# Transposes of queries and keys through a DMA queue instead of TensorE, in a fused attention and FFN layer

### What is the reference?

```python
q = hidden_states @ Wq; k = hidden_states @ Wk; v = hidden_states @ Wv; g = k
# 32 query heads, 8 key heads, each 128 wide
qs = softmax(q); ks_ = softmax(k); gs = log_sigmoid(g) / 16.0
o_lin = gla_scan(qs, ks_, v, gs)              # S = S*exp(g) + k v^T ; o = q S
y = sliding_window_attn(rope(q), rope(k), v)  # window of 64 keys back
o = (0.5 * y + 0.5 * o_lin) @ Wo
x = layernorm(x + o)
gate, up = x @ dequant(w_gate), x @ dequant(w_up)
x = layernorm(x + (silu(gate) * up) @ dequant(w_down))
```

### Which lines change?

The transposes leave TensorE's program, and the copies out of PSUM leave ScalarE's and VectorE's. SyncE issues a DMA transpose for each instead, from `sqr`, `qtr` and `ko` straight into the tiles that the matmuls read. `scores` and `weights_T` wait on those DMAs' semaphores, and several of their other waits are dropped or made once per half. SyncE's loads of `oT` move to ScalarE's queue, and the first loads of `xr` move into SyncE's loop.

```diff
-        def key_transposes(i):
...
-            for h in range(4):
-                mm = t.transpose(TBb[:, 512 + h * 128:512 + (h + 1) * 128],
-                                 sqr[i % 2][:, h * 128:(h + 1) * 128], ident[:])
-                if src is not None:
-                    mm = t.transpose(TBb[:, h * 128:(h + 1) * 128],
-                                     src[:, i % 8, h * 128:(h + 1) * 128], ident[:])
-            mm.then_inc(pe_KT, 1)
...
-        def q_transposes(i):
...
-            for h in range(4):
-                mm = t.transpose(TBb[:, 512 + h * 128:512 + (h + 1) * 128],
-                                 sqr[i % 2][:, h * 128:(h + 1) * 128], ident[:])
-            t.wait_ge(dv_q, n + 1)
-            for h in range(4):
-                mm = t.transpose(TBb[:, h * 128:(h + 1) * 128],
-                                 qtr[i % 2][:, h * 128:(h + 1) * 128], ident[:])
-            mm.then_inc(pe_T, 1)
...
         def scores(i):
             n, tt = QN[i], i % 8
-            t.wait_ge(dv_halo, col(i) // 4 + 1)
-            t.wait_ge(ac_G, 16 + 8 * (col(i) // 4 + 1))
-            if n:
-                t.wait_ge(dv_snm, n)
-                if n // 8 * 7 + tt - 1 > 0:
-                    t.wait_ge(dv_T, n // 8 * 7 + max(tt - 1, 0))
-            t.wait_ge(ac_qT, n + 1)
+            if n % 32 == 0:
+
+                t.wait_ge(dv_halo, col(i) // 4 + 1)
+                for k in K_LIST[16 + 8 * (n // 32) + 6:][:2]:
+                    t.wait_ge(d_sk[k % 2], keys_to(k, KT_LIST))
+                    t.wait_ge(d_ko[k % 2], keys_to(k, KT_LIST[2:]))
+                t.wait_ge(ac_G, 16 + 8 * (col(i) // 4 + 1))
+                if n:
+                    t.wait_ge(dv_snm, n)
+            if n and tt < 2:
+                t.wait_ge(dv_T, n // 8 * 7)
+
+            t.wait_ge(d_sqT[n % 2], 16 * (n // 2 + 1))
...
         def weights_T(i):
             n, tt, kv = QN[i], i % 8, col(i) % 4
-            t.wait_ge(ac_qT, n + 1)
-            if n:
-                t.wait_ge(dv_PT, n)
+            t.wait_ge(d_qT[n % 3], 16 * (n // 3 + 1))
+
...
-        def k_evac(i):
...
-        def q_evac(i):
-            n = QN[i]
-            a.wait_ge(pe_T, n + 1)
-            if n >= 2:
-                a.wait_ge(pe_S, n - 1)
-            a.activation(out=sqT[n % 2][:], in_=TBb[:, 512:1024], func=AF.Copy)
-            if n >= 3:
-                a.wait_ge(pe_O, n - 2)
-            a.activation(out=qT[n % 3][:], in_=TBb[:, 0:512], func=AF.Copy).then_inc(ac_qT, 1)
...
+            if kind(i - 1) == "K" and main(i - 1):
+                k = i - 1
+                y.wait_ge(dv_ko, KN[k] + 1)
+                if KN[k] == 24:
+                    y.wait_ge(pe_PB, 32)
+                y.dma_start_transpose(out=koT[:, :, k % 8 * 128:(k % 8 + 1) * 128],
+                                      in_=ko[:, k % 8, :]).then_inc(d_ko[k % 2], 16)
...
+            if i in KTN:
+
+                y.wait_ge(dv_sk, KTN[i] + 1)
+                if main(i):
+                    dst = skT[:, :, 64 + i % 8 * 128:64 + (i % 8 + 1) * 128]
+                    if KN[i] == 24:
+                        y.wait_ge(pe_S, 32)
+                        y.wait_ge(pe_PB, 32)
+                    y.dma_start_transpose(out=dst, in_=sqr[i % 2][:]).then_inc(d_sk[i % 2], 16)
+                else:
+                    y.dma_start_transpose(out=skTh[:, col(i) * 4:col(i) * 4 + 4, :],
+                                          in_=sqr[i % 2][64:128, :]).then_inc(d_sk[i % 2], 16)
+            if kind(i) == "Q":
+                n = QN[i]
+                y.wait_ge(dv_sq, n + 1)
+                if n >= 2:
+                    y.wait_ge(pe_S, n - 1)
+                y.dma_start_transpose(out=sqT[n % 2][:].rearrange("p (h t) -> p h t", h=4),
+                                      in_=sqr[i % 2][:]).then_inc(d_sqT[n % 2], 16)
+                y.wait_ge(dv_q, n + 1)
+                if n >= 3:
+                    y.wait_ge(pe_O, n - 2)
+                y.dma_start_transpose(out=qT[n % 3][:].rearrange("p (h t) -> p h t", h=4),
+                                      in_=qtr[i % 2][:]).then_inc(d_qT[n % 3], 16)
```

More of the change, by code:

```diff
@@ L223, in bank @@
         return ps[:, i, :]
-    TBb = ps[:, 2, :].bitcast(BF16)
     def row_bank(n):
@@ L239, in sem @@
         return es.enter_context(nc.semaphore(name))
-    pe_dense, pe_w, pe_G, pe_KT, pe_D = (sem(n) for n in ("pe_dense", "pe_w", "pe_G", "pe_KT", "pe_D"))
-    pe_T, pe_S, pe_PB, pe_VB, pe_O = (sem(n) for n in ("pe_T", "pe_S", "pe_PB", "pe_VB", "pe_O"))
+    pe_dense, pe_w, pe_G, pe_D = (sem(n) for n in ("pe_dense", "pe_w", "pe_G", "pe_D"))
+    pe_S, pe_PB, pe_VB, pe_O = (sem(n) for n in ("pe_S", "pe_PB", "pe_VB", "pe_O"))
     pe_x1, pe_gu, pe_dn, pe_wd = (sem(n) for n in ("pe_x1", "pe_gu", "pe_dn", "pe_wd"))
     dv_step, dv_bank, dv_nm, dv_ko, dv_sk = (sem(n) for n in ("dv_step", "dv_bank", "dv_nm", "dv_ko", "dv_sk"))
-    dv_skT, dv_halo, dv_Tp, dv_T, dv_snm = (sem(n) for n in ("dv_skT", "dv_halo", "dv_Tp", "dv_T", "dv_snm"))
+    dv_halo, dv_Tp, dv_T, dv_snm = (sem(n) for n in ("dv_halo", "dv_Tp", "dv_T", "dv_snm"))
+    d_sk, d_ko = [sem("d_sk0"), sem("d_sk1")], [sem("d_ko0"), sem("d_ko1")]
+    d_sqT, d_qT = [sem("d_sqT0"), sem("d_sqT1")], [sem(f"d_qT{i}") for i in range(3)]
     dv_sq, dv_q, dv_PT, dv_P = (sem(n) for n in ("dv_sq", "dv_q", "dv_PT", "dv_P"))
@@ L250, in build_program @@
     ac_step, ac_e, ac_l, ac_enG, ac_G = (sem(n) for n in ("ac_step", "ac_e", "ac_l", "ac_enG", "ac_G"))
-    ac_se, ac_qT, ac_PTp, ac_Sb = (sem(n) for n in ("ac_se", "ac_qT", "ac_PTp", "ac_Sb"))
+    ac_se, ac_PTp, ac_Sb = (sem(n) for n in ("ac_se", "ac_PTp", "ac_Sb"))
     ac_O, ac_sq, ac_row, ac_te, ac_sg, ac_x1, ac_sq2, ac_out = (
@@ L284, in col, with keys_to @@
         return GROUPS[i // 8][1]
+    def keys_to(i, tiles):
+        return 16 * sum(1 for k in tiles if k <= i and k % 2 == i % 2)
     def el_before(i):
@@ L374, in state_sum @@
             mm.then_inc(pe_D, 1)
-        def q_transposes(i):
-            n = QN[i]
-            t.wait_ge(dv_skT, 2 + 8 * (col(i) // 4 + 1))
-            if n:
-                t.wait_ge(ac_qT, n)
-            t.wait_ge(dv_sq, n + 1)
-            for h in range(4):
-                mm = t.transpose(TBb[:, 512 + h * 128:512 + (h + 1) * 128],
-                                 sqr[i % 2][:, h * 128:(h + 1) * 128], ident[:])
-            t.wait_ge(dv_q, n + 1)
-            for h in range(4):
-                mm = t.transpose(TBb[:, h * 128:(h + 1) * 128],
-                                 qtr[i % 2][:, h * 128:(h + 1) * 128], ident[:])
-            mm.then_inc(pe_T, 1)
         def scores(i):
             n, tt = QN[i], i % 8
-            t.wait_ge(dv_halo, col(i) // 4 + 1)
-            t.wait_ge(ac_G, 16 + 8 * (col(i) // 4 + 1))
-            if n:
-                t.wait_ge(dv_snm, n)
-                if n // 8 * 7 + tt - 1 > 0:
-                    t.wait_ge(dv_T, n // 8 * 7 + max(tt - 1, 0))
-            t.wait_ge(ac_qT, n + 1)
+            if n % 32 == 0:
[9 more added lines that the diff above has]
+            t.wait_ge(d_sqT[n % 2], 16 * (n // 2 + 1))
             for h in range(4):
@@ L416, in weights_T @@
             mm.then_inc(pe_PB, 1)
-            if n:
-                t.wait_ge(ac_PTp, n)
             for h in range(4):
@@ L450, in post @@
                 scores(i - 2)
-            for k in KT_LIST:
-                if KT_SLOT.get(k, k + 2) == i:
-                    key_transposes(k)
             for k in V_LIST[:16]:
@@ L459, in post @@
                     gsum(k)
-            if kind(i - 1) == "Q":
-                q_transposes(i - 1)
         for c in range(8):
@@ L603, in k_gate @@
                 if n >= 2:
-                    v.wait_ge(pe_KT, n - 1)
+                    v.wait_ge(d_sk[i % 2], keys_to(i, KT_LIST) - 16)
+                if KN[i] in (24, 25):
+                    v.wait_ge(d_sqT[i % 2], 16 * 16)
                 v.wait_ge(dv_nm, EN[i] + 1)
@@ L627, in k_norm @@
             ins.then_inc(dv_ko, 1)
-        def k_evac(i):
[L631 to L641, removed]
         def halo(kc):
-            v.wait_ge(dv_skT, 2)
+            for k in KT_LIST[:2]:
+                v.wait_ge(d_sk[k % 2], keys_to(k, KT_LIST))
             if kc:
@@ L720, in q_sum @@
             if n >= 2:
-                v.wait_ge(pe_T, n - 1)
+                v.wait_ge(d_sqT[n % 2], 16 * (n // 2))
+            if n % 32 < 2:
+                v.wait_ge(d_sk[i % 2], keys_to(i, KT_LIST))
             v.wait_ge(dv_nm, EN[i] + 1)
@@ L732, in q_norm @@
             v.wait_ge(ac_G, 16 + 8 * (col(i) // 4 + 1))
+            if n >= 2:
+                v.wait_ge(d_qT[(n - 2) % 3], 16 * ((n - 2) // 3 + 1))
             for h in range(4):
@@ L805, in dve_program @@
                 k_gate(i)
-            for k in KT_LIST:
-                if KT_SLOT.get(k, k + 2) == i:
-                    k_evac(k)
             for k in V_LIST[:16]:
@@ L1095, in q_slot @@
                 o_evac(i - 4)
-            if kind(i - 1) == "Q":
```

(24 more changed lines are left out.)

### What did one profiled run look like?

The page is one execution under the profiler, slowest core; times in us unless marked ns, Lnnn a source line. Parts: engine busy times, 40 slices in busy tenths (PEclk is TensorE's granted clock), DMA queues, the critical chain, the costliest instruction groups (busy, mean ns, idle before and its releaser), DMA issues.

```text
span 5281.2 us, 66042 instructions; the slowest of 8 cores (5241.0 to 5281.2 us)
## 1 busy us (share of the span) xinstructions
PE 5125.0 (97%) x24768; PEld 2363.2 (45%) x24768; DVE 2855.0 (54%) x3554; ACT 883.8 (17%) x2631; POOL 244.0 (5%) x344
## 2 busy tenths in 40 slices
PE   6999999998998999999999999999999999999998
PEld 2444544553444444444444444444444444444443
DVE  1344764772203799888998899889881000000001
ACT  2322552552114000000000000000000101120111
POOL 1000000000000000000000000000000000000000
PEclk9999999999999999999999999999999999999999
DMA  9554233346656132222222222222223545684545
GB/s 166 80 89 76 55 74 67 79 107 153 153 148 177 36 121 94 94 93 88 95 93 94 88 92 94 94 93 87 94 87 120 171 158 169 206 264 156 173 167 184
DMA packets 256616, 624.37 MB, mean 118 GB/s; under 512 B 36496, under 2 KB 89360, under 8 KB 250160
## 3 DMA queue, kind: packets, MB, share of 16 engines
q1 hardware_dynamic: 211440, 469.92, 26.1%
q0 software_dynamic: 44864, 150.23, 15.0%
HBM read 591.43 MB, written 153.68 MB: 141 GB/s over the span
## 4 chain that ended last, share of the span: by engine, by line
PE 89%; DMA 5%; another core or an unknown queue 2%; issue 1%; ACT 1%; DVE 1%; SPq 0%; POOL 0%; DVEq 0%; ACTq 0%; POOLq 0%
PE ps L522 45%; PE ps L527 22%; PE ps L311 19%; DMA ring<-wqkv 2%; DMA ring<-wo_t 1%; DMA wd<-wd_sp 1%; PE ps L302 1%; PE ps L401 0%; DMA xr<-x_res 0%; DMA ly<-y_sp 0%; SPq L1317 0%; PE ps L383 0%; ACT Pm L1068 0%; PE ps L387 0%
## 5 line engine op out<-in xcount | busy, mean ns | idle before, releaser
L522 PE MATMUL ps<-x1T,ws 128*128 128x512 bf16 x11008 | 2377.0, 379 | 0.0
L522 PEld LDWEIGHTS ps<-x1T,ws 128*128 128x128 bf16 x11008 | 1077.1, 98 | 1298.2 <-issue 0.6
L527 PE MATMUL ps<-wd,hb 128*128 128x512 bf16 x5504 | 1195.8, 381 | 13.2 <-DMA wd<-wd_sp 13.2
L527 PEld LDWEIGHTS ps<-wd,hb 128*128 128x128 bf16 x5504 | 540.1, 98 | 668.8 <-issue 24.6
L851 DVE TENSOR_TENSOR ws<-ws,ss 128x2048 bf16<-128x2048 int16 x344 | 765.7, 2286 | 8.8
L311 PE MATMUL ps<-ring,xt 128*128 128x512 bf16 x3072 | 680.9, 380 | 8.2 <-DMA ring<-wqkv 8.0
L990 DVE TENSOR_TENSOR yrow<-ps,X 128x512 f32<-128x512 f32 x64 | 40.0, 684 | 1124.0 <-PE ps L527 1124.0
L1193 ACT ACTIVATE SG<-ps 128x512 f32<-128x512 f32 x172 | 102.7, 597 | 2253.8 <-PE ps L522 2170.1
L311 PE MATMUL ps<-ring,oT 128*128 128x512 bf16 x2048 | 451.2, 383 | 25.5 <-DMA ring<-wo_t 12.9
L311 PEld LDWEIGHTS ps<-ring,xt 128*128 128x128 bf16 x3072 | 298.3, 98 | 365.8 <-issue 26.4
L842 DVE TENSOR_TENSOR ws<-ws 128x4096 int16<-128x4096 int16 x172 | 386.6, 2288 | 8.8
(11 more groups left out here) (122 smaller groups left out, 2320.5 us busy)
## 6 DMA issues: line engine op xcount, KB each, us to landing
wd<-wd_sp SPq DMA_DIRECT2D x160, 1024.0 KB, 5.0
wd_sp<-wst SPq DMA_DIRECT2D x32, 2752.0 KB, 8.9
ring<-wqkv POOLq DMA_DIRECT2D x128, 512.0 KB, 16.2
pk<-pk_t SPq DMA_DIRECT2D x86, 528.0 KB, 4.0
ring<-wo_t POOLq DMA_DIRECT2D x64, 512.0 KB, 14.2
dpk<-dpk_t SPq DMA_DIRECT2D x32, 744.0 KB, 12.0
h_sp<-hst SPq DMA_DIRECT2D x172, 128.0 KB, 1.7
xr<-x_res SPq DMA_DIRECT2D x64, 256.0 KB, 4.0
```

Of the source, the lines that this page charges most:

```text
L522: mm = t.matmul(bank(b + mat), ws[f % 4][:, mat * 33 + kt, :], x1T[half][:, kt, :], start=(kt == 0), stop=(kt == 31))
L527: return t.matmul(bank(down_bank(G, tt)), hb_at(kt, kt + 1)[:, 0, tt * 128:(tt + 1) * 128], wd[(11 * G + c) % 3][:, :, kt - CH[c][0], :], ...
```

### What were the times without the change?

| What | Value |
|---|---|
| Median of three runs | 5295.5 us |
| Profiled execution, its own time | 5282.78 us |
| Its span (slowest core) | 5281.2 us |
| TensorE matmul busy | 5125.0 us, 97% of the span |
| VectorE busy | 2855.0 us, 54% |
| ScalarE busy | 883.8 us, 17% |
| Share of TensorE in the chain that ended last | 89% |
| Granted TensorE clock, slowest core | 0.991 |
| Weight ring pieces (512 KB), issue to landing, whole run | 16.2 us for wqkv |
| Stretch 700 to 1000 us (query tiles): TensorE, VectorE, ScalarE busy | 285.9, 178.4, 137.2 us of 300 |
| Mean busy share of the 16 DMA engines in that stretch | 0.34 |

### What did the forecast say?

TensorE was taken as the bound (busy 285.9 of 300 us); 29 us for query transposes, 8 for keys and 8 for the scores' waits make 45, less 8 for DMA waits: a 37 us gain, 5258 us, range 5236 to 5335.

### Did it help?

Slower: a run takes 0.6% more time than it did.

The kernel with the change takes 5328.86 us (median), the kernel before 5294.86 us beside it: the ratio is 1.006 with an interval of 1.0046 to 1.0073, so it is slower by about 32 us. The forecast was 5258 us. Some executions of any of these kernels run at a lower granted TensorE clock and take some 130 to 980 us longer; the ratios leave them out, and without them the median of the changed kernel is 5326 us.

The account below looks back on a forecast made before the run.

Parts of the forecast that it names:

- 8 us off for waits beside bursts and at the start of each half: Query stage: waits for DMA transposes beside weight pieces and for each half's last keys, taking 8 us off 45 us.
- 10 us of slack: Rotated query ready at 907.91, its scores at 918.57: a transpose may take over 10 us unseen.
- strongest way to the other side: SyncE's queue sets the pace, 1.7 us more per query tile: 64 us more, about 5360 us; slower by over 0.5%: 0.23.
- 0.45 us of transposes off each query tile: Eight query transposes on TensorE before the next dense product, 0.056 us each; 29 us for 64 query tiles.
- 8 us in all for the waits ahead of the scores: Up to 0.33 us of issue before the scores; five waits become one or two, put at 8 us.
- transposes off its stream do come off the end: Where the change acts, every column leaving TensorE's stream should come off the end; 45 us together with the scores' waits.
- a tile more before their reader: The scaled query's DMA transpose may go unseen a tile longer than the rotated one's over 10 us.
- the copies taken from ScalarE and VectorE: Copies leaving ScalarE and VectorE were claimed to be worth nothing by themselves.
- the forecast's 8 us for keys: The 72 + 64 key transposes leaving TensorE, 136 x 0.056 us, were to give 8 us.

Follow-up runs that it names:

- the pacing: Changed kernel with five of the eight weight pieces per group issued one per tile over the next group; ratio to the kernel before 0.9971 (0.9958 to 0.9984).

### Why was the prediction wrong?

The forecast was a gain of 37 us, to 5258 us; the kernel became 0.6% slower, 5328.86 against 5294.86 us.

**The main cause.** The DMA transpose of a rotated query lands in 2.4 us when the DMA engines are free and in 15.1 to 17.2 us when it is issued among the eight 512 KB weight pieces that GpSimd sends at the end of each group of eight query tiles. The scores that read it come about 10.5 us after its issue, so TensorE stalls 4.3 to 6.5 us once a group, comes back at a lower granted clock (0.81 in the mean of the next 11 us), and loses about 7 us each time: 50.5 us in seven bursts. With the weight pieces spread over the tiles, and nothing else altered, the same kernel went from a ratio of 1.006 to the kernel before to one of 0.9971; with the rotated queries alone transposed by TensorE again it went to 0.9977. In both a quiet tile took 8.97 us, beside 8.98 in the changed kernel, so it was the stalls that made the difference. Spreading the pieces also sped the kernel before up by some 13 us, but behind this stage; of the 46 us that the spreading gives the changed kernel between its first and last score the old one gets 1.

**The step that failed** was to take 8 us off for waits beside bursts and at the start of each half, on the words that 10 us of slack "should mostly hold"; the bursts cost 50.5 us. The slack was read rightly (10.66 us from the row of the rotated sum to that of the scores). What it was set against was the median of a store in the whole stage, 2.0 us, and a mean DMA share of 34%. Engines that are full for 23 us in every 75, and nearly idle between, come to about such a mean. The median of the transposes after is 2.8 us and says as little; seven of the 64 transposes of rotated queries, one in each burst, made the stalls. The page before warned of it with the 16.2 us of a weight piece: set against the slack, that is 5.5 us for one transpose in each of seven groups, an estimate of 39 us beside the 35.7 measured. That it comes so near is not shown to be more than luck, since the first plain store issued in each such burst of the kernel before landed in 7.5 to 9.6 us, inside the slack; no row before the change showed what a transpose would do there. The forecast did name the weight pieces, also in its strongest way to the other side, but priced them there as a delay of every tile, 5360 us. In quiet stretches the two transposes of a tile hold SyncE's queue for 2 x 1.19 us of some 9 us, so the queue did not set the pace, and no wait for keys shows at the start of a half.

**The gain was also mis-sized.** The forecast counted 0.45 us of transposes off each query tile and 8 us in all for the waits ahead of the scores, 37 us on 64 tiles or 0.58 us each. A quiet tile fell from 9.33 to 8.98 us, 0.35 us or 22 us on 64 tiles, although the waits ahead of the scores, 15.2 us before, went altogether. With TensorE's part shorter, the loop through VectorE became the limit: scores, mask, softmax, rotated sum, scaled query, state update, and then TensorE's state matmul, which is ahead of the next scores, waits 0.36 us. With the state update put first on VectorE the change gained 19 us, and a quiet tile takes 8.39 us, 0.94 us less than before and more than was forecast: 0.45 us are the transposes and 0.33 us the wait ahead of the scores; the rest was not traced. The forecast took VectorE's busy share (178.4 of 300 us) for slack; in a loop that passes through two engines a busy share does not show it.

**A term that was not counted.** The loads of `oT` (the attention outputs that the output projection reads) moved from SyncE's program, where they were issued at 1133.89 us, 36 us ahead of their first reader at 1170.0, to ScalarE's, where they are issued at 1180.57 us behind that tile's softmax, just before the burst of output weights (1182.46 on) and 11 us before TensorE is ready for them; it starts on them at 1205.96, after a wait of 14.6 us. With a second such wait, of 7.4 us, it loses 22.0 us to them. Since it waited 12.6 us for an output tile's evacuation near there before, the net is smaller: from the third-last scores to the first FFN matmul it is 505.9 us before (core 5) and 513.5 after (core 2), about 8 us. With these loads back in SyncE's program, on top of spread pieces and the state update first, one time was 19.5 us lower and the wait was gone.

**What was right.** TensorE bounded the stage before the change, and transposes off its stream do come off the end once nothing else is in the way: without the late landings and with the state update first the kernel ran at 5246.87 us beside 5283.66 us and more. The scaled queries' transposes have a tile more before their reader, as the forecast said, and no matmul waited for them though they landed in up to 20.7 us. That the copies taken from ScalarE and VectorE were worth nothing by themselves is tested by no run. By the terms above, 64 x 0.35 = 22 us gained on queries, the forecast's 8 us for keys (not measured alone; the stretch between the two halves, with half of the keys' transposes, fell from 142.5 to 135.1 us in the medians of the cores), 50 us lost in bursts and 8 us at oT make 28 us lost; the ratio gives 32.

The Trainium skill, page "Advanced Engine Details and Errata", section "X-Bar Transpose (TRN2)", says that such transposes are as fast as regular DMAs. The quiet landings come near it (2.4 us beside 2.0 us, the median of a store of the same size in the kernel before); beside the weight pieces this case differs, with 15.1 to 17.2 us against 7.5 to 9.6 us for the first such store in each burst of the kernel before. The Trainium skill, page "DMA: Bandwidth & Descriptors", section "Queues, rings and completion order", says that a DMA engine goes round its queues packet by packet. That would let a transpose of many small packets fall behind large ones; the packets under 512 B that the profile counts rose from 36496 to 124112 in the execution. No run here shows that these are the packets that the Trainium skill means, nor their order inside an engine, so how the burst delays a transpose stays open; that it does is shown by the pacing.

### What carries over to other kernels?

Before work moves from an engine to a DMA queue, set the time that its reader leaves against the landing time in the busiest stretch, not against a median or a mean DMA share; where a burst exceeds it, spread the burst or leave on the engine those transfers with the shortest time to their reader. When an engine's part of a loop gets shorter, look for the next wait in the loop (here one VectorE instruction in the wrong place) before the whole saving is counted. Loads that move to another engine's program are issued when that engine gets there: check the time of issue, not the place in the loop.

### What did the runs show of the hardware that was not expected?

- A DMA transpose of 128 x 512 bf16 from SBUF to SBUF holds SyncE's queue for 1.19 us and lands in 2.4 us where no burst is under way; beside the eight weight pieces of a burst those of the rotated queries held the queue for up to 6.83 us and landed in 12.6 to 17.2 us (beside the output weights up to 7.13 and 20.1 us), where the first store of the same size in each burst of the kernel before landed in 7.5 to 9.6 us.
- After a wait of 5 us TensorE's next dense product took 9.15 us instead of 7.07, at a mean granted clock of 0.81; a stall of 5.0 us costs about 7.
- Shorter tiles made the stalls longer: with VectorE's wait removed and the bursts left, the waits for rotated queries went from 35.7 to 48.0 us.
